# DeepFM recommender on one core: more dense weights turned on chip, loads put behind the gathers, products run ahead, last k tile doubled

## The chip, the cores and the metric

The kernel runs on one core of a Trainium2 chip, written by hand with one instruction stream for each engine and semaphores between them. TensorE (PE) multiplies, ScalarE (ACT) and VectorE (DVE) do the elementwise work, GpSimd (POOL) issues the gathers, SyncE (SP) issues the other DMA. The metric is device time in microseconds (us) of one execution; lower is better.

## The reference

```
X = X_sparse + offsets                              # 1024 x 26 indices (clipped to the table)
fm1 = sum(fm1_emb[X]) + bias + X_dense @ fm1_dense_W.T + b
A = transpose(emb_tables[:, X, :])                  # 1024 x 26 x 26 x 16
fm2 = sum over i<j of A[b,i,j,:] * A[b,j,i,:]
dnn = A.reshape(1024, 10816) + relu(X_dense @ dense_W.T + dense_b)
h = relu(bn(dnn @ W1.T + b1))                       # 10816 -> 256
h = relu(bn(h @ W2.T + b2))                         # 256 -> 128
return sigmoid(fm1 + fm2 + h @ Wout.T + bout)
```

`bn` is a batch norm over the 1024 rows of the batch.

## The kernel before, in words

The k dimension, 10816 rows of W1, is cut into 85 k tiles of 128 rows (`NKT`); the batch into two halves g of 512. One **unit** is one k tile with one half, so there are `NU` = 170 units. A field f gives three k tiles of its own ("field" tiles) and 32 rows that are left over; the leftovers of four fields make one "tails" tile, copied together by ScalarE (`keep_tails`). The last k tile (84) holds only fields 24 and 25's leftovers, 64 rows, and 64 rows of zero weights.

A unit goes through these stages, each named by its line. PE puts the dense product of the k tile into a PSUM bank (`dense_product`, L746), ScalarE applies relu in place (`make_relu`, L463), PE adds four transposes of gathered rows to it (`transpose`, L768), ScalarE rounds it to fp32r as `xhi` (`make_hi`, L474), VectorE makes `xlo` = x - xhi (`make_lo`, L627), and PE multiplies (`layer1`, L787): for each of the two output tiles t three terms, hi by whi, lo by whi, hi by wlo. PE runs **steps**: in step s it does layer1 of unit s, then, interleaved, the transposes of the units `turned_in(s)` (unit s+2 up to step `EARLY_STEPS`, two units in that step, unit s+3 afterwards) and the dense product of unit s+4. The four PSUM banks `xps` rotate. ScalarE and VectorE go through the same list of steps in their own fixed order. The last `LATE` = 6 units do their t=0 terms in their step and their t=1 terms after all steps.

W1 comes in chunks of two k tiles (`load_w` on SP's queue, four buffers `wraw`), which ScalarE and VectorE split into `whi` (L391) and `wlo` (L633). POOL gathers each field by 8 indirect DMAs of 128 rows, four for each half (L380); four fields fit into `gath`. A field's place is free again when its transposes, its tail copies and ScalarE's `keep` copies (L406, L408, L412) are done. The `keep` copies feed VectorE's products for fm2 (`multiply`, L611): eight tiles for each field, spread over that field's units by `fm2_tiles`, two units ahead of PE's step, and `keep` of a half follows its products.

In the first `G_FIRST` = 3 fields units are ordered three of half 0, then three of half 1; from then on the halves alternate.

The dense weights are needed in nine-fold combinations of bf16 parts. For the first `NKT_EARLY` = 12 k tiles this is made on chip at the start (`split_*`, `turn`, `take_dense`). The rest takes another way: `d1` is loaded (L297), ScalarE and VectorE split it into three bf16 parts by six copies of half a part each (`rest_part`, L449, and `rest_rem`, L561) in steps 7 to 12, SP writes the parts to DRAM (L309) and reads them back in pieces of 8 k tiles (`load_dense`, L324), the first of which dense product 24 waits for.

At the end come batch statistics of the four accumulators, `normalise`, h1 by ScalarE (L509), layer 2 (L841), its statistics (L703), h2 and the logits (L866).

Of the kernel before, what the change touches and what calls it, by code (L numbers as in the profile page):

```python
# [4 lines left out]
P = 128  # L5
# [25 lines left out]
D_FIRST = 12 * P  # L31
# [22 lines left out]
G_FIRST = 3  # L54
# [34 lines left out]
K_ORDER = [r for tile in TILES for r in tile_rows(tile)]  # L89

# [66 lines left out]
def recommender(nc, table, w1t, small, d1, xs, params, w2t, parts, out):  # L157
# [6 lines left out]
    with ctx:  # L164
# [66 lines left out]
        GROUPS = (("x", 0, HALF), ("d", 0, FIRST_KT), ("x", HALF, NBT), ("d", FIRST_KT, NKT_EARLY))  # L231
# [11 lines left out]
        turn_in = [acc[i % 2][i // 2][:].bitcast(bf16) for i in range(len(GROUPS))]  # L243
        xps = [pb(f"xps{i}", [P, HB], f32) for i in range(NPS)]
        l2ps, logits = [xps[q][:, 0:QB] for q in range(NQ)], acc[0][0]
        ident16 = ident[:].bitcast(bf16)
        late_hi, late_lo = (gathr[:, (F - NA + i) % NA, :, :].rearrange("p t c -> p (t c)") for i in range(2))
# [7 lines left out]
        d1_in, xs_in, par_in, par2_in = (sem(n) for n in ("d1_in", "xs_in", "par_in", "par2_in"))  # L255
# [16 lines left out]
        h1_done = [sem(f"h1_done{t}") for t in range(NHT)]  # L272
        h2_dve, h2_act = sem("h2_dve"), sem("h2_act")
# [13 lines left out]
        def _(sp):  # L287
# [4 lines left out]
            for c in range(2, NWRAW):  # L292

                sp.wait_ge(gathered[0][c - 2], 16 * HALF)
                sp.dma_start(wraw[:, c, :], w1t[c]).then_inc(w_in[c], 16)
            sp.wait_ge(gathered[1][0], 16 * HALF)
            sp.dma_start(left[0:DR * DXP, :], d1).then_inc(d1_in, 16)  # L297
# [6 lines left out]
            load_w(NWRAW)  # L304
            sp.dma_start(w2[:], w2t).then_inc(par2_in, 16)

            for j in range(PARTS):
                sp.wait_ge(part_ready, 2 * (j + 1))
                sp.dma_start(parts[j].rearrange("r g c -> (r g) c"), part[0:DR * DXP, j, :]).then_inc(parts_out, 16)  # L309
                if j == 1:  # L310
                    load_w(NWRAW + 1)
# [15 lines left out]
            first = NWRAW + 3  # L327
            for c in range(NWRAW + 2, first):
                load_w(c)
# [55 lines left out]
        def _(act):  # L385
# [29 lines left out]
            def keep_tails(f, g):  # L415

                tiles = slice(g * HALF, (g + 1) * HALF)
                nc.scalar.copy(tails[:, tiles, f % NTAIL, :], gath[:, f % NA, tiles, TAIL:ROW]).then_inc(tails_done, 1)  # L418
# [23 lines left out]
            def rest_part(j, cols):  # L442

                i = 2 * j + HALVES.index(cols)
                if j == 0:
                    act.wait_ge(d1_in, 16)
# [6 lines left out]
            for n in range(len(SPLITS)):  # L453
                split_high(n)
            for n in range(len(SPLITS)):
                split_mid(n)
            for g in range(2):
                take_x(g)
# [18 lines left out]
            for s in range(-D_AHEAD, NU):  # L477
                if s + D_AHEAD < NU and not -T_AHEAD < s <= EARLY_STEPS:
                    make_relu(s + D_AHEAD)
                for u in turned_in(s):  # L480
# [3 lines left out]
                while chunk < NCH and max(0 if chunk else 1 - D_AHEAD, 2 * KPC * chunk - W_AHEAD) <= s:  # L484
                    make_whi(chunk)
                    chunk += 1
                if 0 <= s - REST_FROM < 2 * PARTS:
                    j, h = divmod(s - REST_FROM, 2)
# [4 lines left out]
                for f, g in keeps_at(s + T_AHEAD):  # L493
                    keep(f, g)
# [6 lines left out]
            for t in range(NHT):  # L501
# [5 lines left out]
                for q in range(NQ):  # L507
                    at = q % 2 * QB
                    nc.scalar.activation(h1[:, t, q * QB:(q + 1) * QB], acc[t][q // 2][:, at:at + QB], ACT.Relu,  # L509
# [12 lines left out]
        def _(dve):  # L522
# [48 lines left out]
            for n in range(len(SPLITS)):  # L571
                split_rest(n)
            for n in range(len(SPLITS)):
                split_low(n)
            take_dense(0, FIRST_KT, 1)

# [5 lines left out]
            nc.vector.tensor_scalar(offsets[:, a:b], xf[:, a:b], 0.0, float(V - 1), ALU.max, ALU.min).then_inc(idx_ready, 1)  # L582
            take_dense(FIRST_KT, 2 * FIRST_KT, 3)
            take_dense(2 * FIRST_KT, NKT_EARLY, 3)
# [54 lines left out]
            for s in range(-T_AHEAD, NU):  # L639
                for u in turned_in(s):  # L640
                    make_lo(u)
                while chunk < NCH and max(0, 2 * KPC * chunk - LO_AHEAD) <= s:
                    make_wlo(chunk)
                    chunk += 1
                if 1 <= s - REST_FROM <= 2 * (PARTS - 1):
                    j, h = divmod(s - REST_FROM - 1, 2)
# [3 lines left out]
                if s + T_AHEAD < NU:  # L650
                    for f, t in fm2_tiles(s + T_AHEAD):
# [4 lines left out]
            def normalise(t, bias, g, beta):  # L656
# [12 lines left out]
                nc.vector.scalar_tensor_tensor(out=bn[:, 3, c], in0=bn[:, 4, c], scalar=bn[:, 2, c], in1=bn[:, 2, c],  # L669
                                               op0=ALU.mult, op1=ALU.mult)  # L670
                link(nc.vector.tensor_tensor(bn[:, 1, c], bn[:, 2, c], g, ALU.mult))
# [29 lines left out]
            for q in range(NQ):  # L701
                dve.wait_ge(l2_done, q + 1)
# [13 lines left out]
        def _(pe):  # L716
# [9 lines left out]
            def dense_product(j, half):  # L726

                kt, g = UNITS[j]
                if half == 0:
# [3 lines left out]
                    if j == 3:  # L733
                        pe.wait_ge(x_ready, 2)
                        pe.wait_ge(dense_ready, 3)
# [37 lines left out]
            def layer1(j, first, last):  # L773
# [3 lines left out]
                if first == 0:  # L777
# [3 lines left out]
                    pe.wait_ge(lo_done, j + 1)  # L781
                for i in range(first, last):
                    t, term = divmod(i, 3)
# [140 lines left out]
```

## Time and profile before

| what | us |
|---|---|
| median of 3 runs | 354.87 (354.41 to 355.17) |
| the profiled execution | 354.99, its span 353.2 |
| PE busy | 341.2 (97%), granted clock 0.995 of 2.4 GHz in the mean |
| ACT busy | 264.4 (75%) |
| DVE busy | 232.8 (66%) |
| POOL busy | 212.5 (60%) |

Idle time of an engine costs only where the chain that ends last runs through it. A row of the chain or of the timeline begins with its start in us from the start of the span.

### The profile page before, as it was taken

How to read it: one execution, taken by the hardware profiler on the slowest of the kernel's cores; microseconds unless marked ns; L12 is line 12 of the kernel's file. 1: busy time of each engine (PE TensorE's matmuls, PEld its weight loads, DVE VectorE, ACT ScalarE, POOL GpSimd, SP SyncE). 2: the span in 40 equal slices, each digit the busy share in tenths (PEclk: the TensorE clock that was granted, in tenths of full speed). 3: DMA queues.
4: the chain of work that ended last, by engine and by line, in shares of the span. 5: the costliest groups of instructions: out<-in, count | busy, mean ns of one | idle time of the engine just before them, and what ended most of it. 6: DMA issues, size and time to landing. Idle time of an engine off the chain costs nothing.

```text
span 353.2 us, 6997 instructions
## 1 busy us (share of the span) xinstructions
PE 341.2 (97%) x2152; PEld 280.7 (79%) x2152; DVE 232.8 (66%) x884; ACT 264.4 (75%) x528; POOL 212.5 (60%) x243
## 2 busy tenths in 40 slices
PE   6797999999999999999999999999999999999996
PEld 4585778888888887888888888888888888888675
DVE  5354765555664565665666776768776788877884
ACT  6486987778879788787787777777776777677635
POOL 6777777777777777757557677376766467000000
PEclk9899999999999999999999999999999999999999
DMA  5678789777767776667747667466768587400000
GB/s 146 191 213 249 223 235 315 219 204 196 219 197 204 212 227 193 183 184 200 215 118 212 184 175 226 137 188 191 201 168 192 162 184 159 87 2 1 1 2 0
DMA packets 22451, 60.18 MB, mean 170 GB/s; under 512 B 4962, under 2 KB 5346, under 8 KB 22416
## 3 DMA queue, kind: packets, MB, share of 16 engines
q0 software_dynamic: 13312, 44.42, 46.5%
q1 hardware_dynamic: 8960, 15.33, 14.4%
q8 instruction: 17, 0.28, 0.3%
q14 instruction: 18, 0.15, 0.2%
q10 hardware_dynamic: 144, 0.01, 0.0%
HBM read 58.95 MB, written 0.79 MB: 169 GB/s over the span
## 4 chain that ended last, share of the span: by engine, by line
PE 81%; POOL 9%; issue 4%; DVE 2%; DMA 2%; ACT 1%; DVEq 0%; POOLq 0%; ACTq 0%
PE acc L787 59%; PE xps L768 11%; PE xps L746 11%; POOL gath L380 9%; DMA gath<-table,idx 1%; PE xps L841 1%; DMA kept<-xs 1%; PE acc L866 1%; DVE stats L703 0%; DVE gathr L627 0%; DVE product L611 0%; ACT xhi L474 0%; PE acc L722 0%; DVE wlo L633 0%; ACT xps L463 0%
## 5 line engine op out<-in xcount | busy, mean ns | idle before, releaser
L380 POOL DMA_INDIRECT gath<-table,idx x208 | 205.0, 986 | 68.4 <-issue 58.7
L627 DVE TENSOR_TENSOR xlo<-xps,xhi 128x512 fp32r<-128x512 f32 x167 | 115.4, 691 | 107.6 <-ACT xhi L474 106.1
L463 ACT ACTIVATE xps<-xps 128x512 f32<-128x512 f32 x170 | 99.4, 585 | 67.1 <-PE xps L746 66.2
L787 PE MATMUL acc<-xhi,whi 128*128 128x512 f32 x334 | 145.9, 437 | 0.1
L787 PE MATMUL acc<-xlo,whi 128*128 128x512 f32 x334 | 131.7, 394 | 0.0
L787 PE MATMUL acc<-xhi,wlo 128*128 128x512 f32 x334 | 131.5, 394 | 0.0
L768 PEld LDWEIGHTS xps<-identr,gathr 128*128 128x128 f32 x624 | 81.9, 142 | 28.5 <-DMA gath<-table,idx 5.5
L474 ACT CAST xhi<-xps 128x512 fp32r<-128x512 f32 x167 | 99.1, 594 | 7.1 <-PE xps L768 7.0
L746 PE MATMUL xps<-xd,dense 126*128 126x256 bf16 x340 | 90.2, 286 | 0.0
L768 PE MATMUL xps<-identr,gathr 128*128 128x128 f32 x624 | 84.2, 248 | 5.4 <-DMA gath<-table,idx 4.3
L787 PEld LDWEIGHTS acc<-xhi,wlo 128*128 128x128 f32 x334 | 62.9, 188 | 14.4
L787 PEld LDWEIGHTS acc<-xhi,whi 128*128 128x128 f32 x334 | 65.3, 196 | 8.4 <-issue 0.5
L787 PEld LDWEIGHTS acc<-xlo,whi 128*128 128x128 f32 x334 | 63.6, 190 | 7.1
L611 DVE CUSTOM_DVE_ANT_0 product<-gath,kept 128x16 f32<-128x16 f32 (+11 forms) x192 | 48.9, 262 | 0.0
L611 DVE CUSTOM_DVE_ANT_1 product<-gath,kept 128x208 f32<-128x208 f32 x104 | 38.2, 368 | 0.3
L374 POOL COPY fm<-gath 128x8 f32<-128x8 f32 x26 | 5.9, 228 | 49.3 <-ACT kept L412 38.0
L746 PEld LDWEIGHTS xps<-xd,dense 126*128 126x128 bf16 x340 | 33.0, 98 | 0.3 <-DVE xlo L627 0.3
L633 DVE TENSOR_TENSOR wlo<-wraw,whi 128x512 fp32r<-128x512 f32 x43 | 29.4, 683 | 2.1 <-ACT whi L391 2.1
L391 ACT CAST whi<-wraw 128x512 fp32r<-128x512 f32 x43 | 27.0, 628 | 0.1
L611 DVE DVE_READ_ACCUMULATOR2_ANT fm<- 128x1 f32 x296 | 24.4, 82 | 0.0
L406 ACT COPY kept<-gath 128x832 f32<-128x832 f32 x26 | 23.4, 900 | 0.0
L418 ACT COPY tails<-gath 128x128 f32<-128x128 f32 x52 | 16.1, 310 | 0.0
(78 smaller groups left out, 117.4 us busy)
## 6 DMA issues: line engine op xcount, KB each, us to landing
wraw<-w1t SPq DMA_DIRECT2D x43, 256.0 KB, 3.6
gath<-table,idx POOLq DMA_INDIRECT x208, 3.8
dense<-parts SPq DMA_DIRECT2D x27, 84.0 KB
parts<-dense SPq DMA_DIRECT2D x3, 255.7 KB, 4.0
dense<-d SPq DMA_DIRECT2D x1, 511.4 KB, 6.1
kept<-small SPq DMA_DIRECT2D x1, 140.0 KB, 2.4
w<-w2t SPq DMA_DIRECT2D x1, 128.0 KB, 6.6
kept<-xs SPq DMA_DIRECT2D x1, 104.0 KB, 2.2
```

Of the source, the lines that this page charges most:

```text
L380: nc.gpsimd.indirect_dma_start(gath[:, f % NA, t, :], None, table, bass.IndirectOffsetOnAxis(ap=idx[:, f, t:t + 1], axis=0)).then_inc(gath ...
L391: nc.scalar.copy(whi[:, c % NW, :], wraw[:, c % NWRAW, :]).then_inc(whi_done, 1)
L406: last = nc.scalar.copy(kept[:, tiles, f, :, :], src[:, :, SQ:F, :])
L418: nc.scalar.copy(tails[:, tiles, f % NTAIL, :], gath[:, f % NA, tiles, TAIL:ROW]).then_inc(tails_done, 1)
L463: nc.scalar.activation(xps[u % NPS][:], xps[u % NPS][:], ACT.Relu).then_inc(relu_done, 1)
L474: nc.scalar.copy(x_at(xhi, late_hi, u), xps[u % NPS][:]).then_inc(hi_done, 1)
L611: nc.vector.tensor_tensor_reduce(product[:, n % 2, 0:width].rearrange("p (j d) -> p j d", d=D_EMB), a[:, at:at + width].rearrange("p (j d) ...
L627: nc.vector.tensor_tensor(x_at(xlo, late_lo, u), xps[u % NPS][:], x_at(xhi, late_hi, u).bitcast(f32), ALU.subtract).then_inc(lo_done, 1)
L633: nc.vector.tensor_tensor(wlo[:, c % NW, :], wraw[:, c % NWRAW, :], whi[:, c % NW, :].bitcast(f32), ALU.subtract).then_inc(wlo_done, 1)
L746: ins = nc.tensor.matmul(xps[j % NPS][:, cols], dense[0:SPLIT_K, kt * P:(kt + 1) * P], xd[0:SPLIT_K, at:at + n], start=(half == 0), stop=( ...
L768: ins = nc.tensor.matmul(xps[j % NPS][:, q * P:(q + 1) * P].bitcast(f32r), rows, identr[:], start=False, stop=(q == HALF - 1), is_transpos ...
L787: ins = nc.tensor.matmul(acc[t][g][:], weights, moving, start=(kt == 0 and term == 0), stop=(kt == NKT - 1 and term == 2))
```

## The change

Five things are changed together.

1. `D_FIRST` goes from 12 to 20 k tiles: 8 more k tiles of dense weights are split and turned on chip at the start, in a fifth group of turns. The rest (`d1`) gets smaller (halves of 520 and 521 columns instead of 584 and 585) and is loaded in two halves, behind the gathers of field 3 half 1 and field 4 half 0. The six `rest_part` copies move from steps 7 to 12 to steps 21, 24, 25, 26, 27, 28. The first piece from DRAM is now waited for by dense product 40.
2. Loads of W1 chunks 2 to 9 each wait until a certain gather has landed (`behind`).
3. `G_FIRST` is 4, so field 3 too has its half 0 first, and `EARLY_STEPS` is 32, so the transposes are made two units ahead up to step 32 instead of step 8.
4. `products_in` lets VectorE's products (and ScalarE's `keep`) run further ahead, by one more unit each ten steps from step 110 on, up to 8 units at step 160.
5. The last k tile has its 64 rows twice. VectorE overwrites the second copy with xlo, so one product by whi does both the hi and the lo term, and the term lo by whi is left out there. In the end part, h1 of t=1 is made in pieces of 128, 128, 256 and 256 columns on ScalarE and 256 columns on VectorE, and two instructions of `normalise` change places.

```diff
-D_FIRST = 12 * P
+D_FIRST = 20 * P
+MID_KT = 12
-REST_FROM = 7
+REST_STEPS = (21, 24, 25, 26, 27, 28)
-EARLY_STEPS = 8
+EARLY_STEPS = 32
-G_FIRST = 3
+G_FIRST = 4
+LAST_ROWS = K1 - (NKT - 1) * P
+PAIRED = range(F // NTAIL * NTAIL, F)
+def products_in(s):
+    def reached(at):
+        return at + 2 + max(0, (at - 100) // 10)
+    return range(reached(s - 1) + 1, min(reached(s) + 1, NU))
...
+            def behind(f, g):
+                sp.wait_ge(gathered[f % NA][g], 16 * HALF * (f // NA + 1))
             def load_w(c):
-                sp.wait_ge(wlo_done, c - NWRAW + 1)
+                if c >= NWRAW:
+                    sp.wait_ge(wlo_done, c - NWRAW + 1)
+            for c, (f, g) in ((2, (0, 0)), (3, (0, 1)), (4, (1, 1)), (5, (2, 0)), (6, (2, 1)), (7, (3, 0))):
+                behind(f, g)
+                load_w(c)
+            for h, (f, g) in enumerate(((3, 1), (4, 0))):
+                behind(f, g)
+                sp.dma_start(left[0:DR * DXP, HALVES[h]], d1[:, HALVES[h]]).then_inc(d1_in[h], 16)
+            for c, (f, g) in ((8, (4, 1)), (9, (5, 0))):
+                behind(f, g)
+                load_w(c)
...
+                if s == -T_AHEAD:
+                    take_x(1)
+                    make_whi(0)
+                    chunk = 1
...
-                for f, g in keeps_at(s + T_AHEAD):
-                    keep(f, g)
+                for v in products_in(s):
+                    for f, g in keeps_at(v):
+                        keep(f, g)
...
+                if UNITS[u][0] == NKT - 1:
+                    low = slice(LAST_ROWS, P)
+                    x = x_at(xhi, late_hi, u)[low]
+                    nc.vector.tensor_tensor(x, xps[u % NPS][low, :], x.bitcast(f32), ALU.subtract).then_inc(lo_done, 1)
+                    return
...
+                    if kt == NKT - 1 and term == 1:
+                        continue
...
-            stay_warm(10, xps[NPS - 1])
+            for bank in (3, 4):
+                turn(bank)
+            stay_warm(4, xps[NPS - 1])
...
+            dve.wait_ge(norm_done, 2)
+            a, b = H1_DVE
+            o = h1[:, 1, a:b]
+            link(nc.vector.tensor_scalar(o, acc[1][1][:, a - HB:b - HB], bn[:, 5, 1:2], bn[:, 6, 1:2], ALU.mult, ALU.add))
+            nc.vector.tensor_scalar_max(o, o, 0.0).then_inc(h1_dve, 1)
...
+    w1[K1:NKT * P] = w1[K1 - LAST_ROWS:K1]
+    dw[:, K1:NKT * P] = dw[:, K1 - LAST_ROWS:K1]
```

ScalarE in step 26 of the changed kernel (`hi` of unit 28, relu, chunk 8, half a part, `keep`), which is the fullest of the new steps:

```order
L502 CAST xhi<-xps 128x512
L491 ACTIVATE xps<-xps 128x512
L412 CAST whi<-wraw 128x512
L476 CAST dense<-dense 112x521
L427 COPY kept<-gath 128x4x208
```

The `dense` copy there stood in steps 7 to 12 before; in step 26 the kernel before has only the other four.

VectorE at the end of the kernel before, from `make_lo` of unit 167 to that of unit 169 (L611 are products of field 25):

```order
L627 TENSOR_TENSOR gathr<-xps,gathr 128x512
L611 ISA product,fm<-gath,kept 128x208
L611 ISA fm 128x1
L611 ISA product,fm<-gath,kept 128x192
L611 ISA fm 128x1
L627 TENSOR_TENSOR gathr<-xps,gathr 128x512
L611 ISA product,fm<-gath,kept 128x208
L611 ISA fm 128x1
L611 ISA product,fm<-gath,kept 128x192
L611 ISA fm 128x1
L627 TENSOR_TENSOR gathr<-xps,gathr 128x512
```

The same place in the changed kernel, from `make_lo` of units 164 to 166 on:

```order
L670 TENSOR_TENSOR xlo<-xps,xhi 128x512 x3
L676 TENSOR_TENSOR wlo<-wraw,whi 128x512
L670 TENSOR_TENSOR gathr<-xps,gathr 128x512
L668 TENSOR_TENSOR gathr<-xps,gathr 64x512 x2
L726 BN_STATS stats<-acc 128x6 x2
```

No product stands between the last six `make_lo` any more, and the last two are on 64 partitions.

PE at the end of the t=0 pass before, layer1 of units 167, 168 and 169 (acc01 is t=0 of half 1, acc00 of half 0):

```order
L787 MATMUL acc01<-gathr,whi 128x512 x2
L787 MATMUL acc01<-gathr,wlo 128x512
L787 MATMUL acc00<-gathr,whi 128x512 x2
L787 MATMUL acc00<-gathr,wlo 128x512
L787 MATMUL acc01<-gathr,whi 128x512 x2
L787 MATMUL acc01<-gathr,wlo 128x512
```

and in the changed kernel:

```order
L841 MATMUL acc01<-gathr,whi 128x512 x2
L841 MATMUL acc01<-gathr,wlo 128x512
L841 MATMUL acc00<-gathr,whi 128x512
L841 MATMUL acc00<-gathr,wlo 128x512
L841 MATMUL acc01<-gathr,whi 128x512
L841 MATMUL acc01<-gathr,wlo 128x512
```

Units 168 and 169 have one matmul fewer each, and the same again in the t=1 pass.

## Rows read from the trace of the kernel before

**Rows 1.** The page's part 4, the chain that ended last, by engine

```profile
PE 81%; POOL 9%; issue 4%; DVE 2%; DMA 2%; ACT 1%; DVEq 0%; POOLq 0%; ACTq 0%
```

**Rows 2.** Timeline, PE: first matmul of steps 7, 8, 17 and 164

```profile
27.41 0.48 PE L787 MATMUL acc<-xhi,whi 128*128 128x512 f32 x1
...
31.11 0.48 PE L787 MATMUL acc<-xhi,whi 128*128 128x512 f32 x1
...
50.52 0.48 PE L787 MATMUL acc<-xhi,whi 128*128 128x512 f32 x1
...
329.29 0.48 PE L787 MATMUL acc<-xhi,whi 128*128 128x512 f32 x1
```

**Rows 3.** The chain in order of time: layer1 of one step

```profile
54.54 1.39 PE acc L787 x6
```

**Rows 4.** Waits from 11 to 60 us: total, times, longest

```profile
PE xps L768 <- DMA gath<-table,idx: 4.3, 3, 2.4
...
PE xps L768 <- ACT xps L463: 0.9, 2, 0.6
```

**Rows 5.** Timeline, 22 to 56 us: the load of d1, gathers, transposes that waited

```profile
22.47 0.36 SPq L297 DMA_DIRECT2D dense<-d  x1
...
23.99 1.11 POOL L380 DMA_INDIRECT gath<-table,idx  x1 [0.30 <-issue]
...
30.61 0.36 PE L768 MATMUL xps<-identr,gathr 128*128 128x128 f32 x2 [1.58 <-DMA gath<-table,idx]
...
50.03 0.36 PE L768 MATMUL xps<-identr,gathr 128*128 128x128 f32 x2 [0.41 <-DMA gath<-table,idx]
...
55.56 0.95 POOL L380 DMA_INDIRECT gath<-table,idx  x1 [0.30 <-issue]
```

**Rows 6.** The page's part 6, DMA: count, KB each, us from issue to landing

```profile
wraw<-w1t SPq DMA_DIRECT2D x43, 256.0 KB, 3.6
gath<-table,idx POOLq DMA_INDIRECT x208, 3.8
...
parts<-dense SPq DMA_DIRECT2D x3, 255.7 KB, 4.0
```

**Rows 7.** Groups by shape: count, busy us, mean ns, idle before

```profile
L463 ACT ACTIVATE xps<-xps 128x512 f32<-128x512 f32 x170 | 99.4, 585 | 67.1 <-PE xps L746 66.2
L474 ACT CAST xhi<-xps 128x512 fp32r<-128x512 f32 x167 | 99.1, 594 | 7.1 <-PE xps L768 7.0
L611 DVE CUSTOM_DVE_ANT_1 product<-gath,kept 128x208 f32<-128x208 f32 x104 | 38.2, 368 | 0.3
...
L391 ACT CAST whi<-wraw 128x512 fp32r<-128x512 f32 x43 | 27.0, 628 | 0.1
...
L406 ACT COPY kept<-gath 128x832 f32<-128x832 f32 x26 | 23.4, 900 | 0.0
...
L449 ACT CAST dense<-dense 112x584 bf16<-112x584 f32 x3 | 2.1, 684 | 0.0
```

**Rows 8.** Timeline, 333 to 342 us: the end of layer 1

```profile
333.74 0.59 ACT L474 CAST gathr<-xps 128x512 fp32r<-128x512 f32 x1 [0.18 <-PE xps L768]
...
335.39 0.69 DVE L627 TENSOR_TENSOR gathr<-xps,gathr 128x512 fp32r<-128x512 f32 x1
...
336.13 0.73 PE L787 MATMUL acc<-gathr,whi 128*128 128x512 f32 x2
336.93 0.40 PE L787 MATMUL acc<-xhi,whi 128*128 128x512 f32 x1
337.13 0.70 DVE L681 BATCH_NORM_STATS2 stats<-acc 128x6 f32<-128x512 f32 x1 [0.41 <-PE acc L787]
...
341.31 0.70 DVE L681 BATCH_NORM_STATS2 stats<-acc 128x6 f32<-128x512 f32 x1
```

**Rows 9.** Timeline, 343 to 347 us: h1 of t=1 and layer 2

```profile
343.59 1.93 ACT L509 ACTIVATE kept<-acc,bn 128x256 f32<-128x256 f32 x4 [1.00 <-DVE bn L674]
344.20 2.07 PE L841 MATMUL xps<-kept,w 128*128 128x256 f32 x8
```

More of the change, by code:

```diff
@@ L246, in recommender @@
         ident16 = ident[:].bitcast(bf16)
+        H1_ACT = ([(q * QB, (q + 1) * QB) for q in range(NQ)], [(0, P), (P, QB), (QB, 2 * QB), (2 * QB, 3 * QB)])
+        H1_DVE = (3 * QB, 4 * QB)
+        L2_ORDER = (0, 3, 1, 2)
         late_hi, late_lo = (gathr[:, (F - NA + i) % NA, :, :].rearrange("p t c -> p (t c)") for i in range(2))
@@ L310, in _ @@
                 if j == 1:
-                    load_w(NWRAW + 1)
+                    load_w(10)
             sp.wait_ge(parts_out, 16 * PARTS)
@@ L326, in _ @@
             load_dense(D_FIRST, D_PIECE)
-            first = NWRAW + 3
-            for c in range(NWRAW + 2, first):
-                load_w(c)
+            sp.dma_start(w2[:], w2t).then_inc(par2_in, 16)
+            first = 11
             turns = (NCH - first) // NWRAW - 1
@@ L417, in keep_tails @@
                 tiles = slice(g * HALF, (g + 1) * HALF)
-                nc.scalar.copy(tails[:, tiles, f % NTAIL, :], gath[:, f % NA, tiles, TAIL:ROW]).then_inc(tails_done, 1)
+                src = gath[:, f % NA, tiles, TAIL:ROW]
+                if f in PAIRED:
+                    places = slice(f % NTAIL, NTAIL, len(PAIRED))
+                    nc.scalar.copy(tails[:, tiles, places, :],
+                                   src[:, :, None, :].to_broadcast([P, HALF, 2, TAILW])).then_inc(tails_done, 1)
+                else:
+                    nc.scalar.copy(tails[:, tiles, f % NTAIL, :], src).then_inc(tails_done, 1)
             act.dma_start(par[:], params).then_inc(par_in, 16)
@@ L452, in _ @@
             act.wait_ge(small_in, 16)
-            for n in range(len(SPLITS)):
+            for n in range(2):
                 split_high(n)
-            for n in range(len(SPLITS)):
+            for n in range(2):
                 split_mid(n)
-            for g in range(2):
-                take_x(g)
+            split_high(2)
+            take_x(0)
+            split_mid(2)
             def make_relu(u):
@@ L483, in _ @@
                     make_relu(s + D_AHEAD)
-                while chunk < NCH and max(0 if chunk else 1 - D_AHEAD, 2 * KPC * chunk - W_AHEAD) <= s:
+                while chunk < NCH and 0 < chunk and max(0, 2 * KPC * chunk - W_AHEAD) <= s:
                     make_whi(chunk)
                     chunk += 1
-                if 0 <= s - REST_FROM < 2 * PARTS:
-                    j, h = divmod(s - REST_FROM, 2)
+                if s in REST_STEPS:
+                    j, h = divmod(REST_STEPS.index(s), 2)
                     rest_part(j, HALVES[h])
@@ L822, in _ @@
             pe.wait_ge(ident_ready, 3)
-            for bank in range(len(GROUPS)):
+            for bank in range(3):
                 turn(bank)
@@ L837, in _, with layer2 @@
                     layer1(j, 3, 6)
-            def layer2(t, q):
-                return nc.tensor.matmul(l2ps[q], w2[:, t, :], h1[:, t, q * QB:(q + 1) * QB],
-                                        start=(t == 0), stop=(t == NHT - 1))
+            def layer2(t, a, b):
+                q = a // QB
+                return nc.tensor.matmul(l2ps[q][:, a - q * QB:b - q * QB], w2[:, t, :], h1[:, t, a:b],
+                                        start=(t == 0), stop=(t == NHT - 1), skip_group_check=True)
             pe.wait_ge(par_in, 16)
             pe.wait_ge(par2_in, 16)
-            for q in range(NQ):
-                pe.wait_ge(h1_done[0], q + 1)
-                layer2(0, q)
+            for i, (a, b) in enumerate(H1_ACT[0]):
+                pe.wait_ge(h1_done[0], i + 1)
+                layer2(0, a, b)
             for t in range(NBT):
@@ L852, in _, with layer2_act @@
             stay_warm(10, acc[0][1])
-            for q in range(NQ):
-                pe.wait_ge(h1_done[1], q + 1)
-                layer2(1, q).then_inc(l2_done, 1)
+            def layer2_act(i):
+                pe.wait_ge(h1_done[1], i + 1)
+                return layer2(1, *H1_ACT[1][i])
+            layer2_act(0)
+            layer2_act(1).then_inc(l2_done, 1)
+            pe.wait_ge(h1_dve, 1)
+            layer2(1, *H1_DVE).then_inc(l2_done, 1)
+            for i in (2, 3):
+                layer2_act(i).then_inc(l2_done, 1)
             pe.wait_ge(sum_done, 1)
```

59 lines of the change are left out of this document (31 added, 28 removed).

## The prediction

> **What bounds it now.** I read the page's chain first: PE is 81% of it, and the largest other engine is POOL with 9% [rows 1]. So PE's stream sets the time, and only places where PE waits can be won or lost. The timeline gives its pace: step 17 begins at 50.52 and step 164 at 329.29, so 147 steps take 278.77, 1.896 each [rows 2]. Of that, layer1 is 1.39, or 0.232 for a matmul [rows 3]; the other 0.5 is four transposes and a dense product. Two places do not keep this pace.
>
> The head: steps 7 to 17 go from 27.41 to 50.52, 23.11 where ten steps at pace are 18.96. So 4.15 us are lost. Step 7 alone, with the transposes of unit 9 in it, takes 3.70 instead of 1.90 [rows 2]; it waits for field 1 half 1, whose last gather was issued at 23.99 and let the transposes go at 30.61, 6.6 us later [rows 5], where the median gather lands after 3.8 [rows 6]. At 22.47 the whole load of d1 had been issued [rows 5]. A second wait, for field 3 half 1, ends at 50.03 [rows 5]. The waits for gathers from 11 to 60 us are 4.3, the ones for ScalarE's relu 0.9 [rows 4]; some of the rest is issue time behind the same ScalarE work.
>
> The end: the last unit's xhi begins at 333.74, its xlo only at 335.39, and its first layer1 matmul at 336.13 [rows 8]. The statistics of t=0 half 1 start at 337.13, those of t=1 half 1 at 341.31.
>
> **The head, part by part.** With d1 moved away, nothing large is loaded while field 1 half 1 lands: 23.99 + 3.8 = 27.8 [rows 5, 6]. Unit 9's transposes come up 1.39 after 27.41, at 28.80, and no longer wait. Two ahead instead of three, and half 0 of field 3 first, also put the later gathers back: unit 21 (field 3 half 1) is turned in step 19 at 27.41 + 12 x 1.896 + 1.39 = 51.6, and half 1 of field 3 was there at 50.03 [rows 5]. What remains is field 4 half 1, unit 25, turned in step 23. That is at 27.41 + 16 x 1.896 + 0.13 (a small stall below) + 1.39 = 59.3. Its last gather is issued at 55.56 [rows 5], and POOL's issue is not changed. It lands at 59.4 by the median [rows 6] and at 60.8 if half of the delay of 2.8 (6.6 less 3.8) returns, since half of d1 now goes out beside it. I take 59.7, a wait of 0.4; bounds 0 and 1.5. The Trainium skill, DMA: Bandwidth & Descriptors, section Issuing engines are not separate DMA queues, has DMAs of all issuers run on the same 16 engines and interleave; by it the halves of d1 and the chunks cost the gathers of field 4 what they spare those of field 1, the wait would be 1.5, and the sum below 1.1 smaller.
>
> Against that stands ScalarE. A step has room 1.896. hi and relu take 0.594 and 0.585 by their rows [rows 7], a little less back to back, so about 0.9 is left. In the two-ahead order hi, xlo (0.7) must follow the transposes within two steps; this leaves some 0.6 to 0.7 of lateness before PE stands. I went through steps 7 to 32 with whi 0.63, keep 0.90, half a part at most 0.68 [rows 7]:
> - step 10 has whi, keep and a tail copy: 0.13.
> - step 26 has whi, half a part and keep, about 2.0 where 0.9 has room, and the next two steps half a part each, with VectorE's remainders behind them: PE waits for xlo in steps 29 and 30, 0.85 in all.
> - step 32 turns two units: 0.3 for four more transposes on PE (less than the 0.5 of a step's), and 0.4 of late relu behind two hi. The kernel before has this in its step 8, so it is in the 4.15.
>
> So the changed head loses 0.3 + 0.13 + 0.85 + 0.4 + 0.4 = 2.1 instead of 4.15: gain 2.05. Bounds: nothing of ScalarE's late work shows and no wait, loss 0.3, gain 3.85; all six copies of half a part lie on the path, 6 x 0.684 = 4.1, gain 0.
>
> The first steps: 8 more k tiles are split and turned, about doubling the copies for them. They lie in the time up to the landing of the first gathers and behind it, where VectorE and ScalarE have slack; zero, because the steps up to 7 hang on the gathers. Chunks 8 and 9 wait for gathers at about 59.7 and 66 and land 3.6 later [rows 6], at 63.3 and 70; ScalarE asks for them in steps 26 and 30, at about 66 and 74. Hidden by 3 us or more; if the cover went, ScalarE would stand, relu would be late next, and PE with it.
>
> **Products ahead, in the middle.** Work only moves, some 10% more per step on VectorE from step 100 on (66% busy), and xlo there is ready well over a step before its use. One place is new: in step 110 two units' products fall together, and `keep` of field 17 half 0 waits for a product that VectorE makes in the same step, behind hi and xlo. So ScalarE waits about two products of 0.37 [rows 7] and runs the copy late: 0.4 on PE; bounds 0 and 0.8.
>
> **The end.** hi of unit 169 ends at 333.74 + 0.59 = 334.33 [rows 8]; relu and hi up to it hang on each other and on PE, not on VectorE, and stay. Without products xlo follows at once, 334.38 to 335.07. PE starts unit 169 at 335.13 instead of 336.13: 1.0. With one matmul fewer, its t=0 ends another 0.23 (and the shorter pair another 0.1) earlier, so the statistics at 337.13 move to 335.8: 1.3. In the t=1 pass two more matmuls are gone, so PE, which ends before the statistics at 341.31, ends at 339.4 or earlier (341.3 - 1.0 - 4 x 0.232). But VectorE's chain, statistics, normalise, statistics, two sums, statistics, takes from 337.13 to 341.31 = 4.18 in any case [rows 8], and then ends at 335.8 + 4.18 = 340.0. So 1.3 counts and not 1.9: the doubled tile's second half is hidden behind VectorE. Bounds 0.9 (if VectorE's last statistics overlap less) and 1.9.
>
> h1 and layer 2: PE needs 0.46 for each of four pieces (2.07 for the eight halves) [rows 9], starting 0.61 after ScalarE (344.20 less 343.59). Smaller first pieces start it some 0.1 earlier, but then four pieces' worth of PE still follow: gain 0 to 0.2, taken 0. The exchange in normalise: 0.
>
> **Sum** against the profiled 354.99: 2.05 - 0.4 + 1.3 = 2.95, gives 352.04; the median lies 0.12 below the profiled execution, so 351.9.
>
> **Rivals.**
> - A, as above: own range 350.7 to 353.0. Chance 0.60.
> - B, ScalarE does not stall PE: only the wait of 0.4 and the double turn cost something in the head (gain 3.45 to 3.85), and nothing at step 110. 354.87 - 3.6 - 1.3 = 350.0. For it: relu waits for PE in the groups, 66 us [rows 7], so there is slack in the mean. Against: step 26. 0.14.
> - C, the head gives nothing: the copies that were moved behind field 3 lie on the path, or field 4's gathers are late by 1.5, while before they lay beside waits for gathers. 354.87 - 1.3 + 0.4 = 354.0 down to 353.1. Chance 0.16.
> - D, slower: the first piece of dense weights from DRAM is late. The last half part ends near 72 (step 28), writing takes 4.0 and reading 3.6 by the nearest row [rows 6], with issue 81 to 82; dense product 40 stands in step 36 at 27.41 + 29 x 1.896 + 2.1 + 1.4 = 85.9. It has 4 us of cover. The kernel gets slower only if the two transfers take over 7.6 us longer than these rows. Each us beyond 4 costs one, as everything is queued behind that product: 9 late gives 356.9. 0.04.
> - The rest, 0.06, is no change: gains in the end lost to a late chunk in the head.
>
> Faster by over 0.2% (0.7 us, about what the measurement tells from no change): 0.60 + 0.14 + 0.15 = 0.89; same 0.07; slower 0.04. The range 350.0 to 353.8 leaves out about half of B and a quarter of C, and D: 0.17.
>
> **What would show it.** Step 7 has no wait for a gather and takes 1.9; one wait for field 4 half 1 near 59 us of under 1.5; stalls of PE for xlo and relu around steps 28 to 33; no wait at dense product 40. xlo of unit 169 follows its xhi at once; its statistics begin 1.3 earlier relative to that xhi, and those of t=1 half 1 start when VectorE comes to them, not PE. It would be wrong if gathers of fields 2 to 4 land 5 us or more after issue, if two-ahead turning stalls PE in many steps of 8 to 32 and not in three, or if POOL issues the gathers at other times.

## The result and the profile after

| | median, us | of runs | ratio to before, 95% interval | span of the profiled run |
|---|---|---|---|---|
| before | 354.22 (353.4 to 355.17) | 6 | 1 | 353.2 |
| changed | 351.50 (350.76 to 352.18) | 6 | 0.9918 [0.9898, 0.9939] | 349.7 |

The change makes the kernel 0.8% faster: the medians are 2.72 apart. The profiled execution took 351.48, so its span is 3.5 shorter than that of before. The profiled execution of before, 354.99, lies 0.77 above its median, so 0.8 of the 3.5 is the difference between these two executions and their medians; in which stretch it lies isn't known. The page's part 4, the chain by engine, answers to [rows 1]:

```profile
PE 89%; DVE 4%; ACT 3%; issue 2%; DMA 1%; SPq 0%; DVEq 0%; ACTq 0%
```

POOL, which had 9% of the chain, is gone from it, and PE has grown from 81% to 89%. The timeline of PE, first matmul of steps 7, 8, 17 and 164, answers to [rows 2]:

```profile
27.39 0.48 PE L841 MATMUL acc<-xhi,whi 128*128 128x512 f32 x1
...
29.27 0.48 PE L841 MATMUL acc<-xhi,whi 128*128 128x512 f32 x1
...
46.53 0.47 PE L841 MATMUL acc<-xhi,whi 128*128 128x512 f32 x1
...
327.14 0.48 PE L841 MATMUL acc<-xhi,whi 128*128 128x512 f32 x1
```

Step 7 takes 1.88 instead of 3.70, and step 17 begins 3.99 earlier. Step 164 is only 2.15 earlier, so 1.84 is given back on the way. The waits from 11 to 60 us answer to [rows 4]:

```profile
DVE xlo L670 <- ACT xhi L502: 18.3, 19, 1.6
...
ACT xps L491 <- PE xps L795: 0.9, 1, 0.9
...
PEld acc L841 <- DVE xlo L670: 0.2, 1, 0.2
```

Of the two lines of before, PE for a gather (4.3) and PE for ScalarE's relu (0.9), neither stands there any more. The timeline from 23 to 60 us, POOL, SP and PE, answers to [rows 5]:

```profile
23.18 1.42 POOL L401 DMA_INDIRECT gath<-table,idx  x1 [0.30 <-issue]
...
28.85 0.29 PE L817 MATMUL xps<-identr,gathr 128*128 128x128 f32 x2
...
47.14 5.75 SPq L324 DMA_DIRECT2D dense<-d  x2
...
54.10 0.95 POOL L401 DMA_INDIRECT gath<-table,idx  x1 [0.31 <-issue]
...
59.28 0.29 PE L817 MATMUL xps<-identr,gathr 128*128 128x128 f32 x2
```

The last gather of field 4 is issued at 54.10 where it was 55.56 before, 1.46 earlier, and the transposes of unit 25 at 59.28 wait for nothing. This gather lands 3.3 us after its issue, at 57.4.

Where time is given back: the timeline of ScalarE, VectorE and PE from 67 to 70 us (steps 27 to 29 on PE), and from 229 to 230.3 us (step 112):

```profile
67.08 0.64 ACT L476 CAST dense<-dense 112x521 bf16<-112x521 f32 x1
67.61 0.90 ACT L427 COPY kept<-gath 128x832 f32<-128x832 f32 x1
68.41 0.59 ACT L502 CAST xhi<-xps 128x512 fp32r<-128x512 f32 x1
...
69.02 0.69 DVE L670 TENSOR_TENSOR xlo<-xps,xhi 128x512 fp32r<-128x512 f32 x1 [1.38 <-ACT xhi L502]
...
69.77 0.50 PE L841 MATMUL acc<-xhi,whi 128*128 128x512 f32 x1 [0.34 <-DVE xlo L670]
...
229.05 0.63 ACT L433 COPY kept<-gath 128x512 f32<-128x512 f32 x1 [0.68 <-DVE fm L648]
...
230.21 0.36 PE L817 MATMUL xps<-identr,gathr 128*128 128x128 f32 x2 [0.21 <-ACT xps L491]
```

In the first, half a part (67.08) and the copy of a half field (67.61) stand ahead of hi on ScalarE; hi is late, VectorE's xlo waits 1.38 for it, and PE waits for xlo: step 28 takes 2.45. In the second, ScalarE's `keep` waits 0.68 for a product, relu and with it the transposes come late, and step 112 takes 2.34.

The end of layer 1, the timeline from 331 to 342 us, answers to [rows 8] and [rows 9]:

```profile
331.44 1.47 DVE L668 TENSOR_TENSOR gathr<-xps,gathr 64x512 fp32r<-64x512 f32 x2 [0.79 <-ACT gathr L502]
331.60 0.59 ACT L502 CAST gathr<-xps 128x512 fp32r<-128x512 f32 x1 [0.19 <-PE xps L817]
...
332.96 0.50 PE L841 MATMUL acc<-gathr,whi 128*128 128x512 f32 x1
333.03 1.40 DVE L726 BATCH_NORM_STATS2 stats<-acc 128x6 f32<-128x512 f32 x2
...
336.98 0.45 DVE L737 TENSOR_REDUCE fin<-fm 128x8 f32<-128x296 f32 x1
337.02 0.39 PE L841 MATMUL acc<-gathr,wlo 128*128 128x512 f32 x1
...
337.86 0.69 DVE L726 BATCH_NORM_STATS2 stats<-acc 128x6 f32<-128x512 f32 x1
...
340.13 1.72 ACT L544 ACTIVATE kept<-acc,bn 128x128 f32<-128x128 f32 x4 [1.01 <-DVE bn L719]
340.64 2.13 PE L901 MATMUL xps<-kept,w 128*128 128x128 f32 x10 [0.21 <-ACT kept L544]
```

The xlo of the last two units form one row, VectorE's next work after the wait. The statistics of t=0 half 1 begin in the second half of the row at 333.03, at 333.74: 6.60 after step 164 began, where it was 7.84. Those of t=1 half 1 begin at 337.86, 10.72 after it instead of 12.02. PE's last matmul of t=1 ends at 337.41, so VectorE comes 0.45 too late for it.

### The profile page after: what moved, and what is told of

Read it like the earlier page. It is cut to its first block, busy times and chain, and to the rows that moved or that the text cites. A ratio compares the mean times of both kernels' runs of the same rounds, so it can differ in the third digit from the quotient of the medians.

```text
span 349.7 us, 6985 instructions
## 1 busy us (share of the span) xinstructions
PE 341.9 (98%) x2152; PEld 282.0 (81%) x2152; DVE 235.1 (67%) x888; ACT 265.3 (76%) x528; POOL 210.8 (60%) x243
## 4 chain that ended last, share of the span: by engine, by line
PE 89%; DVE 4%; ACT 3%; issue 2%; DMA 1%; SPq 0%; DVEq 0%; ACTq 0%
PE acc L841 63%; PE xps L817 12%; PE xps L795 12%; PE acc L858 1%; ACT xps L491 1%; DVE stats L726 1%; ACT xhi L502 1%; DMA kept<-small 1%; PE acc L934 1%; DVE stats L753 0%; ACT whi L412 0%; DVE kept L582 0%; ACT kept L427 0%; PE xps L772 0%; PE xps L901 0%
## 5 line engine op out<-in xcount | busy, mean ns | idle before, releaser
L401 POOL DMA_INDIRECT gath<-table,idx x208 | 202.7, 975 | 67.6 <-issue 57.9
L395 POOL COPY fm<-gath 128x8 f32<-128x8 f32 x26 | 6.6, 253 | 49.6 <-PE xps L817 37.6
L445 ACT COPY tails<-gath 128x128 f32<-128x128 f32 x48 | 14.8, 307 | 0.0
```

Of the source, the lines that this page charges most:

```text
L401: nc.gpsimd.indirect_dma_start(gath[:, f % NA, t, :], None, table, bass.IndirectOffsetOnAxis(ap=idx[:, f, t:t + 1], axis=0)).then_inc(gath ...
L445: nc.scalar.copy(tails[:, tiles, f % NTAIL, :], src).then_inc(tails_done, 1)
```

## The experiments

"Step n" is PE's, told by its first layer1 matmul. The first steps differ from trace to trace by more than the edits explain: step 7 begins between 27.3 and 28.1 in the variants with the same order of turns (26.6 in e12, which leaves out an input of wlo). So effects of a few tenths are read between two steps of one profile; the medians decide only where their intervals do. All ratios are to the kernel before.

| kernel | median | ratio, interval | span |
|---|---|---|---|
| e1, d1 early | 351.74 | 0.9910 [0.9885, 0.9936] | 350.0 |
| e2, turns as before | 352.43 | 0.9941 [0.9917, 0.9965] | 350.0 |
| e3, products not ahead | 352.67 | 0.9938 [0.9918, 0.9959] | 350.6 |
| e4, no doubled tile | 351.96 | 0.9927 [0.9906, 0.9948] | 350.7 |
| e5, step 26 freed | 350.84 | 0.9906 [0.9890, 0.9923] | 349.2 |
| e6, all doubled products a step sooner | 351.87 | 0.9942 [0.9925, 0.9959] | 350.0 |
| e7, sums early | 350.97 | 0.9913 [0.9896, 0.9929] | 349.2 |
| e8, e5 to e7 together | 350.76 | 0.9904 [0.9888, 0.9921] | 349.0 |
| e9, loads as before | 352.39 | 0.9952 [0.9932, 0.9972] | 351.0 |
| e10, d1 whole and early | 351.37 | one run | 349.6 |
| e11, the version with three edits | 349.99 | 0.9876 [0.9860, 0.9893] | 348.2 |
| e12, wlo from one tensor | 350.57 | one run | 348.8 |

**What held field 1 half 1: e1, e10, e9.** All three put early loads back behind field 1 half 0 and leave the rest of the changed kernel. What is loaded here is left out at its later place, and where d1 is one load ScalarE waits for the whole of it.

```diff
             behind(1, 0)
+            for h in range(2):                  # e1: d1 in halves
+                sp.dma_start(left[0:DR * DXP, HALVES[h]], d1[:, HALVES[h]]).then_inc(d1_in[h], 16)
+            sp.dma_start(left[0:DR * DXP, :], d1).then_inc(d1_in[0], 16)   # e9, e10: d1 whole
+            load_w(4)                                                      # e9 alone
+            sp.dma_start(w2[:], w2t).then_inc(par2_in, 16)                 # e9 alone
```

> The changed kernel, but both halves of d1 are issued behind the gathers of field 1 half 0, as before, and not behind fields 3 and 4. Theory A (the load of d1 is what held field 1 half 1 back): unit 9's transposes in step 7 wait for the gather again, step 7 takes up to 3.7 us instead of 1.89, nothing gives it back, and the span is near 351.5 against 349.7. Rival (the order of units and of the small loads was the gain; chunk 4 and w2, which were issued beside d1 before, are not moved back here): step 7 takes 1.89 and the span stays at 349.7. In between, 0.5 to 1.2 us in step 7, says that both loads share the blame.

> The same, but behind field 1 half 0 comes only d1 as one load; chunk 4 stays behind field 1 half 1 and w2 behind the dense weights. Theory A (it takes the sum): step 7 takes 1.9 to 2.2. Rival: one load of this size holds the gathers, where two halves with a wait of one behind the other's issue did not; then step 7 takes 2.5 us or more here too.

> The changed kernel with its early loads as they stood before the change: behind field 1 half 0 (near 22.5 us) come d1 as one load, chunk 4 and w2, one after the other, some 850 KB. Theory A: the long wait of step 7 in the kernel before came from the sum of these loads beside the gathers of field 1 half 1, no one of them alone; then step 7 takes 3.0 to 3.7 us again instead of 1.9, the gathers issued near 23 land 6 us or more later, and of the 3.99 us by which step 17 begins earlier about 1.5 are lost. Rival: the loads had no part in it, and the change of the field order or of POOL's pace removed the wait; then step 7 takes 1.9 to 2.1 as when d1's two halves stood here alone.

In e1 step 7 took 1.89, in e10 1.88: no wait shows, so e1's theory A, that the load of d1 is what PE waited for, fails. In e9 the wait is back. Its timeline from 23 to 31 us:

```profile
23.02 0.36 SPq L323 DMA_DIRECT2D dense<-d  x1
23.42 0.43 SPq L317 DMA_DIRECT2D wraw<-w1t  x1
23.44 0.94 POOL L404 DMA_INDIRECT gath<-table,idx  x1 [0.30 <-issue]
23.89 0.43 SPq L325 DMA_DIRECT2D w<-w2t  x1
...
30.11 0.36 PE L820 MATMUL xps<-identr,gathr 128*128 128x128 f32 x2 [0.37 <-DMA gath<-table,idx]
```

The last gather of field 1 was issued at 23.44 and let the transposes go at 30.11, 6.67 later; in the kernel before it was 6.62 [rows 5]. So the theory that it takes the sum of the three loads before PE has to wait holds, and neither of its rivals does. The size of step 7, expected at 3.0 to 3.7, was 2.49: PE was later here (step 7 at 28.11 instead of 27.39; the granted clock was 0.97 from 15 to 20 us), so it asked later for the same gather. Had it come at 28.80, as in the kernel before, the step would have taken 3.2 by this sum (30.11 - 28.80 + 1.89). The kernel before took 3.70, as POOL issued this gather 0.55 later there (23.99 for 23.44). The windows from 25 to 30 us, of the kernel before, e9, e10 and the changed kernel, show how full the DMA engines were (a row has the stretch, its length, the busy time and instructions of PE, PEld, DVE, ACT and POOL, the granted clock, the DMA engines' busy share and GB/s):

```profile
25.00:30.00 5.00, 4.03 (x26) 3.03 (x24) 2.28 (x12) 2.75 (x6) 3.78 (x5) 1.00 1.04 299
```

```profile
15.00:20.00 5.00, 4.98 (x26) 3.83 (x25) 3.09 (x6) 3.12 (x8) 3.78 (x5) 0.97 0.78 225
...
25.00:30.00 5.00, 4.73 (x29) 3.60 (x27) 2.77 (x12) 3.45 (x8) 3.78 (x5) 1.00 1.00 334
```

```profile
25.00:30.00 5.00, 5.00 (x35) 4.21 (x33) 2.26 (x12) 3.31 (x8) 3.78 (x5) 1.00 0.85 216
```

```profile
25.00:30.00 5.00, 5.00 (x35) 4.21 (x33) 2.27 (x12) 3.31 (x8) 3.78 (x5) 1.00 0.71 192
```

With d1 alone the share is 0.85 and no transpose waits; with all three it is 1.00, and the gather comes some 2.9 later than the median of 3.8 [rows 6]. That no transpose waits doesn't mean that d1 alone costs the gather nothing. The packet records of the traces show when the last data packet of this gather ends, counted from its issue: 3.3 in the changed kernel, 4.3 in e1 and in e10, 5.4 in e9 and 5.5 before. So d1 delays it by 1.0, and chunk 4 and w2 by another 1.1. In e9 and before the transposes go 1.1 to 1.25 after that packet, which in e10 would be 28.6 to 28.8, and PE comes for them at 28.85: d1 alone uses up nearly all the room that there was. How the 1.1 divides between chunk 4 and w2 wasn't tried.

**What the order of the turns is worth: e2.**

```diff
-G_FIRST = 4
+G_FIRST = 3
-EARLY_STEPS = 32
+EARLY_STEPS = 8
```

> The changed kernel with the unit order and the turning distance of before (three fields with half 0 first, two ahead only up to step 8), all loads and copies as changed. Theory A: unit 19 (field 3 half 1) is turned in step 16 and waits for its gather until about 49.5 us, so step 17 starts near 49.7 instead of 46.5; the stalls of steps 28 to 34 behind ScalarE, some 1.4 us, mostly go, since three ahead has more room; span near 351.4. Rival 1 (the loads alone were the gain): 349.7. Rival 2 (stalls behind ScalarE come as before also three ahead): 352.8.

Step 17 begins at 47.82 (changed: 46.53), step 35 at 82.39 (82.08). The wait for field 3 half 1 does come back, ending at 47.33, after 1.2 us. But the cost of the double turn goes from step 32 to step 8, where it is smaller (2.24 and 2.16 for two steps, instead of 2.55 and 2.10), and the difference at step 35 is 0.31. But e2 reached step 7 earlier, at 26.96, and the wait took up that lead: from step 7 to step 35 it needs 55.43 and the changed kernel 54.69, which is 0.74 more. The order is thus worth 0.3 to 0.7, less than half of the 1.7 expected. The stall of step 28, which was expected mostly to go with three ahead, stays too (the step takes 2.37). The medians put the order at 0.9, with an uncertainty of about as much.

**The middle and the end: e3 and e4.**

```diff
 # e3
-        return at + 2 + max(0, (at - 100) // 10)
+        return at + 2
 # e4
-PAIRED = range(F // NTAIL * NTAIL, F)
+PAIRED = ()
```

(e4 also drops the doubled rows of the weights, the shorter xlo and the left-out matmuls.)

> The changed kernel with VectorE's products (and keep) two units ahead throughout, as before. Theory A: the stall of 0.45 us in step 112 goes, and in the last units xlo comes behind the products again, so the statistics of t=0 half 1 start 1.0 us later relative to step 164; span near 350.3 against 349.7. Rival (the last xlo were not late for the products but for ScalarE): no change at the end and 0.45 less, 349.3.

> The changed kernel without the doubled last k tile (four more matmuls, xlo of the last two units on 128 partitions, short tail copies). Theory A (VectorE's chain ends last before the statistics of t=1 half 1, with 0.45 us to spare over PE): of 4 x 0.23 = 0.93 us of PE only 0.3 to 0.55 shows; span near 350.2. Rival (PE's stream is the chain to the end): 350.6.

Read from step 164 to the statistics of t=1 half 1:

| | step 164 | statistics | between |
|---|---|---|---|
| before | 329.29 | 341.31 | 12.02 |
| e3: doubled tile alone | 326.70 | 338.80 | 12.10 |
| e4: products ahead alone | 327.86 | 338.84 | 10.98 |
| changed: both | 327.14 | 337.86 | 10.72 |

The products ahead are worth 1.04 at the end, the doubled tile 0.26 on top of that and nothing without them. (The span of e4, 350.7, is where its rival would have it, but e4 was already 0.64 behind the changed kernel at step 7; the stretch in the table leaves that out.) In e3 VectorE is still late with the last xlo, and a matmul fewer on PE only makes PE wait longer. In e3 steps 112 and 113 also begin 1.89 apart, and step 164 is 0.44 earlier: the stall of step 112 belongs to the products ahead, which beside the doubled tile are thus worth 1.38 less 0.44.

**The stalls that were left: e5, e6, e7, e8, e11.**

```diff
 # e5
-REST_STEPS = (21, 24, 25, 26, 27, 28)
+REST_STEPS = (21, 23, 24, 25, 27, 28)
 # e6
-        return at + 2 + max(0, (at - 100) // 10)
+        return at + 2 + max(0, (at - 99) // 10)
 # e7: the two reductions of VectorE's end, moved into its loop
+                if s == NU - 8:
+                    link(nc.vector.tensor_reduce(fin[:, 1, :], fm2[:], AX.X, ALU.add))
+                if s == NU - 6:
+                    link(nc.vector.tensor_reduce(fin[:, 0, :], fm1[:].rearrange("p f t -> p t f"), AX.X, ALU.add))
 # e11: e5 and e7, and
+        return at + 2 + max(0, (at - 100 + (at == 109)) // 10)
```

> The changed kernel with one number moved: the six copies of half a part are made in steps 21, 23, 24, 25, 27 and 28 instead of 21, 24, 25, 26, 27 and 28, so step 26, where the copies of a chunk and of a half field stand already, has none. Theory A: the 0.56 us that step 28 to 29 loses (it takes 2.45 instead of 1.89) is ScalarE's lateness from step 26, handed on to xlo; then that step takes 1.9 to 2.1 here, no other step of 20 to 33 grows by more than 0.1, step 35 begins 0.3 to 0.55 earlier relative to step 20, and the time falls by as much. Rival: the stall is the sum of the copies in steps 24 to 28, wherever they stand; then the loss only moves to another step of 23 to 30 and step 35 minus step 20 stays within 0.1.

Steps 28 and 29 of e5 on PE begin 1.91 apart instead of 2.45, and no other step grew:

```profile
67.42 0.48 PE L841 MATMUL acc<-xhi,whi 128*128 128x512 f32 x1
...
69.33 0.50 PE L841 MATMUL acc<-xhi,whi 128*128 128x512 f32 x1
```

Theory A holds: it is the place of one copy, not the sum of them.

> The changed kernel with one number moved: the products run ahead by (step - 99) // 10 instead of (step - 100) // 10, so the steps in which two units' products fall together come one step earlier, and the keep of field 17 half 0 stands behind a product that VectorE made a step before. Theory A: the 0.45 us that PE loses in step 112 comes from ScalarE's wait for that product; then no step of 100 to 125 takes over 2.0, step 164 begins 0.3 to 0.5 earlier relative to step 100. Rival: the alignment only changes which keep has to wait, or the stall comes from the double load of VectorE itself; then a stall of 0.3 to 0.5 shows in another step between 100 and 165 and nothing is won.

Step 112 takes 1.89, but step 141 now 2.80. The timeline of e6 there:

```profile
283.80 0.42 DVE L648 CUSTOM_DVE_ANT_1 product<-gath,kept 128x208 f32<-128x208 f32 x1
...
284.49 0.35 ACT L433 COPY kept<-gath 128x192 f32<-128x192 f32 x1 [1.74 <-DVE fm L648]
284.75 0.58 ACT L491 ACTIVATE xps<-xps 128x512 f32<-128x512 f32 x1
...
285.38 0.37 PE L817 MATMUL xps<-identr,gathr 128*128 128x128 f32 x2 [0.67 <-ACT xps L491]
```

The rival holds. `keep` waits 1.74 for a product that VectorE makes behind an xlo and a wlo. By the program's order a step takes two units' products six times. With (at - 100) one `keep` stands behind a product made in the same such step, that of field 17 half 0 in step 110; with (at - 99) again one, that of field 22 half 0 in step 139, and it is dearer (0.91 for 0.45).

> The changed kernel with VectorE's two sums over the products (0.5 us or so together at the end, between the statistics of t=0 and of t=1) made in its idle time in steps 162 and 164. Theory A: at the end VectorE's chain is the bound of t=1 half 1, by 0.45 us (its statistics start at 337.86, PE's last matmul ends at 337.41); then they start here when PE ends, 0.4 to 0.5 earlier, the time falls by 0.4, and making PE's part still shorter would now pay. Rival: PE's last matmul holds them (its end in the trace is modelled); then they start within 0.1 of where they did and nothing is won.

The statistics of t=1 half 1 in e7:

```profile
337.36 0.70 DVE L732 BATCH_NORM_STATS2 stats<-acc 128x6 f32<-128x512 f32 x1 [0.47 <-PE acc L843]
```

They begin 10.30 after step 164 (327.06) instead of 10.72, 0.42 less, and now wait for PE. Theory A holds.

> The three edits together (copies of half a part without step 26, products ahead one step sooner, the two sums early). If each theory A holds, they add, as they lie in three separate stretches: 0.45 + 0.45 + 0.4 = 1.3 less than the changed kernel, a profiled span near 348.4 and a time near 350.2. If only one of them holds, 0.4 less, near 351.1.

The span is 349.0, not the 348.4 expected: 0.54, 0.45 and 0.42 are won, but 0.91 is lost in step 141 as in e6 (by this sum 349.2).

> The changed kernel with three edits: no copy of half a part in step 26, the two sums early, and the first doubled products one step sooner (step 109) with all others as they are. In the order of this kernel no keep then waits for a product that is made in its own step behind another unit's. Theory A: each of the stalls at steps 28, 112 and the end is a separate 0.54, 0.45 and 0.47, and no new one comes; step 164 begins near 326.1, the profiled span is 348.2 to 348.4, the time near 350.0. Rival: a stall comes back elsewhere, as 0.9 did in step 141 when all doubled steps were moved; then the span is 348.7 or more.

In e11 the first matmul of step 164, and the statistics of t=1 half 1:

```profile
326.07 0.48 PE L843 MATMUL acc<-xhi,whi 128*128 128x512 f32 x1
```

```profile
336.38 0.70 DVE L732 BATCH_NORM_STATS2 stats<-acc 128x6 f32<-128x512 f32 x1 [0.48 <-PE acc L843]
```

Both stalls are gone with no new one, the span is 348.2 and the median 349.99. Its interval lies wholly below that of the changed kernel: of 4.3 us that e11 gains over before, the change has given 2.7 and the three edits the rest. It is the fastest version.

**Why POOL issued earlier: e12.** Beside each other in the changed kernel's timeline:

```profile
23.11 0.68 DVE L676 TENSOR_TENSOR wlo<-wraw,whi 128x512 fp32r<-128x512 f32 x1
23.18 1.42 POOL L401 DMA_INDIRECT gath<-table,idx  x1 [0.30 <-issue]
...
59.19 0.69 DVE L596 TENSOR_TENSOR dense<-dense 112x520 f32<-112x520 f32 x1
59.29 1.55 POOL L401 DMA_INDIRECT gath<-table,idx  x1 [0.30 <-issue]
```

Most gathers keep POOL for 0.95, a few for 1.15 to 1.55. Counted in the traces, 14 of 208 in the kernel before were over 1.15, all of them started while VectorE ran a TENSOR_TENSOR whose two inputs lie in SBUF (11 wlo, 2 dense remainders, one of the early splits), and 8 of 208 in the changed kernel, 7 of them so.

```diff
-                nc.vector.tensor_tensor(wlo[:, c % NW, :], wraw[:, c % NWRAW, :],
-                                        whi[:, c % NW, :].bitcast(f32), ALU.subtract).then_inc(wlo_done, 1)
+                nc.vector.tensor_scalar_max(wlo[:, c % NW, :], wraw[:, c % NWRAW, :], 0.0).then_inc(wlo_done, 1)
```

> The changed kernel with VectorE's wlo made from wraw alone (the larger of wraw and 0) instead of wraw less whi, so this instruction reads one tensor in SBUF and not two; the low part of the weights is left out of the result. Theory A: the gathers that take 1.15 to 1.55 us on POOL instead of 0.95 are those that start while VectorE reads two tensors of SBUF; then the ones beside wlo (six or so of 208 in each run) are gone and at most two or three remain, beside the dense remainders and the products. Rival: any full-rate instruction of VectorE in SBUF does it; then about as many gathers beside wlo are over 1.15 us as before.

Three of 208 were left over 1.15, none beside wlo: one beside a dense remainder, as before, one beside a product, and one of 1.21 beside a copy with one input. The group of wlo, the gather beside that copy, the longest gather beside this wlo, and for comparison a gather beside xlo in the changed kernel:

```profile
L676 DVE TENSOR_SCALAR wlo<-wraw 128x512 fp32r<-128x512 f32 x43 | 18.9, 439 | 1.3 <-ACT whi L412 1.3
```

```profile
28.05 0.52 DVE L632 COPY kept<-gath 128x704 f32<-128x704 f32 x1
28.18 1.21 POOL L401 DMA_INDIRECT gath<-table,idx  x1 [0.30 <-issue]
...
237.49 0.42 DVE L676 TENSOR_SCALAR wlo<-wraw 128x512 fp32r<-128x512 f32 x1
237.63 1.10 POOL L401 DMA_INDIRECT gath<-table,idx  x1 [0.30 <-issue]
```

```profile
56.69 0.69 DVE L670 TENSOR_TENSOR xlo<-xps,xhi 128x512 fp32r<-128x512 f32 x1 [0.93 <-ACT xhi L502]
56.79 0.95 POOL L401 DMA_INDIRECT gath<-table,idx  x1 [0.30 <-issue]
```

The count came out as theory A has it, but its reason isn't borne out. This wlo is shorter, 439 ns for 683, so less of it is left when a gather starts beside it; and what is left decides. The gather at 237.63 starts with 0.28 of wlo to run and takes 1.10; the one at 28.18 has 0.39 of a copy with one input to run beside it and takes 1.21. With the same stretch to run, instructions with two inputs in SBUF give the same times (last section). Xlo, as long as wlo but with one of its two inputs in PSUM, doesn't hold a gather. So the rival's claim, that one input in SBUF will do, fits the traces better; its sign, as many long gathers as before, could not come, since the edit made the instruction shorter too.

## Why the prediction was right, and which steps of it were not

351.9 was predicted and 351.50 measured. The gain by the medians is 2.72 where 2.97 was predicted from a base of 354.87. The profiles, in which the terms are read, are 3.50 apart, so the terms below hold 0.8 in all that the medians don't show. By the profile the sum was 2.05 - 0.4 + 1.3 = 2.95 and came out as 2.58 - 0.43 + 1.35 = 3.50:

- **Head, 2.05 predicted, 2.58 measured** (step 35 at 82.08 for 84.66). The largest part of the 0.53 is the wait of 0.4 for field 4 half 1, which didn't come. Two steps of the prediction failed there, and by its own numbers either was enough. One is "POOL's issue is not changed", which the prediction also names as a sign of being wrong: fewer gathers were held up, those ahead of field 4's last one took POOL 38.1 in all instead of 39.6, and with that nearly all of the 1.46 is told. The other is the landing, put at 4.1 after issue (59.7 less 55.56) since half of d1 goes out beside it; it was 3.3. It was there at 57.4, and PE came for it at 59.28.
- **What held field 1 half 1.** The prediction named the load of d1, and with it moved the wait went. But e1 and e10 show that d1 alone, which delays the gather by 1.0, doesn't yet make PE wait; it took d1, chunk 4 and w2 together, 2.1 (e9). The outcome was right, the cause too narrow: with d1 left where it was, and only chunk 4 and w2 moved, step 17 begins 0.16 later (e1), and step 7 was 0.15 later already.
- **ScalarE's late work.** Predicted: 0.13 in step 10, 0.85 in steps 29 and 30, 0.7 for the double turn. Measured over 1.89: 0.23 in step 12, 0.56 and 0.07 in steps 28 and 29, 0.66 and 0.21 in steps 32 and 33. The places and the mechanism were right within two steps; the stall after step 26 was mis-sized, 0.63 in all for 0.85, and the double turn was 0.17 dearer. e5 shows that the copy in step 26 makes the 0.56.
- **The doubling of the first turns**, predicted as zero: step 0 began at 14.13 instead of 13.53, but variants with the same turns began at anything from 13.52 (e6) to 14.79 (e4), so it isn't shown that the added turns cost these 0.6. Up to there a late start is hidden as predicted: in e6 PE waited in step 4 for a gather, and step 7 stood at 27.32 (changed: 27.39). In e4 the cover didn't reach: step 7 began 0.64 late, at 28.03.
- **Step 110, 0.4 predicted, 0.45 measured** (PE's step 112). The mechanism was as told, and e3 and e6 show it by taking it away.
- **The end, 1.3 predicted, 1.24 measured** for t=0 half 1, and 1.30 up to t=1 half 1, where VectorE was the bound as predicted (e7). Its parts were 1.0 and 0.33; e3 and e4 have them at 1.04 and 0.26.
- **h1 and layer 2, 0 predicted, 0.05 measured**: from those statistics to the end of the span 11.84 for 11.89.
- **Rivals.** B was wrong at step 26 and at step 110; the wait of 0.4, which it has too, didn't come. C and D didn't come: the first dense piece, whose last part was sent to DRAM at 71.6 and which was read back from 75.7 on, was there before dense product 40 in step 36 (83.98), where PE doesn't wait. The Trainium skill, DMA: Bandwidth & Descriptors, section Issuing engines are not separate DMA queues, has the DMAs of all issuers interleave on the same engines. The runs agree: loads on SP's queue delay the last gather of field 1 half 1 by 2.1 in e9, where the DMA share is 1.00, and by 1.0 in e10, where it is 0.85. The wait of 1.5 that the prediction worked out by it was too much for two halves of d1 that are issued some 5 us apart; measured was 0.

## What to carry to other kernels

A late transfer need not be held by the one largest load beside it: here the delays added up, 1.0 from the largest and 1.1 from two smaller ones, and PE waited only for the sum. Look at the DMA share of the stretch, add up all that is issued in it, and don't take "nothing waited" for "nothing was delayed". When an engine's list has room on average, look for the step in which two or three occasional copies meet; moving one number took away 0.54. Work that runs ahead on one engine must not put a producer behind other work in the very step in which another engine's queue waits for it: here such meetings can be counted from the order of the program, and e11, chosen in this way, did what was expected of it to 0.1 us.

## What the runs showed of the hardware

An indirect gather takes POOL 0.95 us, unless it starts while VectorE runs an instruction with all its tensors in SBUF. Then it takes as long as that instruction still has to run, and some 0.82 us more; so the last 0.1 us of an instruction cost nothing, and one that had only just begun to run costs up to 0.6. In the fourteen traces (2912 gathers), of the gathers that started at least 0.05 us after such an instruction and with 0.25 to 0.30 us of it to run,

- 26 beside a TENSOR_TENSOR with two inputs in SBUF took 1.07 to 1.12,
- 9 beside a copy or wlo with one input in SBUF took 1.07 to 1.11,
- 54 beside a product took 1.07 to 1.14,
- 60 beside an instruction that reads PSUM, xlo above all, took 0.94 to 0.97.

With 0.40 to 0.50 us to run it is 1.23 to 1.43 beside the first (34 gathers) and 0.94 to 1.06 beside the last (196). So it is not the number of inputs that tells them apart here. The long gathers are mostly beside wlo and the dense remainders because these, at 0.68 to 0.76 us, have the most left to run. Dense remainders held a gather by up to 0.16 us more than this sum gives; why isn't known.

The Trainium skill, GPSIMD Engine Reference, section Specifications, has GpSimd share its SBUF interfaces with VectorE, with contention when VectorE has two SBUF inputs or runs in a 2-port performance mode. The traces agree for the instructions with two inputs in SBUF. Those with one would have to run in such a mode; which mode an instruction ran in no trace here shows.

Where gathers are issued one behind another, such delays add up: 1.46 us between two kernels here, after 39 gathers. What was not tried is to keep a gather and these instructions apart on purpose.
